# New orders of work in the start-up and in the last unit of a fused mixer and feed-forward kernel

**Profiler page.** One profiled execution on the slowest core, in us unless ns is written; L12 is line 12 of the kernel. 1 busy time (PEld: TensorE's weight loads), 2 busy tenths in 40 slices (PEclk: granted clock), 3 DMA queues, 4 the chain that ended last, 5 costly groups with the idle time before them and its releaser, 6 DMA issues. The chain is left out here.

```text
span 1612.4 us, 27350 instructions
## 1 busy us (share of the span) xinstructions
PE 1583.8 (98%) x9104; PEld 1300.3 (81%) x9104; DVE 1347.6 (84%) x1877; ACT 1220.1 (76%) x2363; POOL 1231.6 (76%) x1019
## 2 busy tenths in 40 slices
PE   8899999999999999999999999999999999999997
PEld 6678888888888888888888888888888888888764
DVE  6677798879978799787988889887998879888886
ACT  5878778787778877887877877888677877788742
POOL 4478878786887868778787878878779686877883
PEclk9999999999999999999999999999999999999999
DMA  3553324334243433333243332423324243242311
GB/s 115 190 178 99 122 73 138 109 96 125 86 141 98 122 99 99 128 99 122 81 127 119 98 122 81 156 82 115 111 86 153 81 122 98 99 146 87 132 52 47
DMA packets 87148, 178.69 MB, mean 111 GB/s; under 512 B 16480, under 2 KB 20576, under 8 KB 86624
## 3 DMA queue, kind: packets, MB, share of 16 engines
q1 hardware_dynamic: 83760, 175.72, 34.5%
q10 hardware_dynamic: 3248, 1.22, 0.3%
HBM read 172.17 MB, written 4.72 MB: 110 GB/s over the span
## 5 line engine op out<-in xcount | busy, mean ns | idle before, releaser
L505 PE MATMUL proj<-x_hi,w_hi 128*128 128x512 f32 x1160 | 462.2, 398 | 12.6 <-DVE x_lo L1274 6.9
L506 PE MATMUL proj<-x_lo,w_hi 128*128 128x512 f32 x1160 | 453.0, 390 | 0.0
L507 PE MATMUL proj<-x_hi,w_lo 128*128 128x512 f32 x1160 | 452.9, 390 | 0.0
L996 POOL TENSOR_TENSOR w_lo<-raw,w_hi 128x512 fp32r<-128x512 f32 x209 | 284.1, 1364 | 101.3 <-ACT w_hi L732 98.6
L1149 DVE SCALAR_TENSOR_TENSOR hs<-proj,uch,hs 128x511 f32<-128x511 f32 (+2 forms) x384 | 285.4, 744 | 49.0 <-ACT hs L759 44.2
L813 ACT ACTIVATE decay<-decay,tok 128x128 f32<-128x128 f32 x1024 | 312.4, 391 | 0.0
L505 PEld LDWEIGHTS proj<-x_hi,w_hi 128*128 128x128 f32 x1160 | 218.8, 189 | 59.0 <-issue 12.4
L507 PEld LDWEIGHTS proj<-x_hi,w_lo 128*128 128x128 f32 x1160 | 218.4, 188 | 46.2
L506 PEld LDWEIGHTS proj<-x_lo,w_hi 128*128 128x128 f32 x1160 | 218.9, 189 | 42.0
L1178 DVE TENSOR_TENSOR decay<-decay,cb 128x1024 f32<-128x1024 f32 x128 | 198.5, 1551 | 57.3 <-ACT decay L831 55.7
L1054 POOL TENSOR_TENSOR dh<-dh,eac 128x512 f32<-128x512 f32 x96 | 129.0, 1344 | 143.3 <-DVE eac L1209 143.3
(11 more groups left out here) (129 smaller groups left out, 3026.6 us busy)
## 6 DMA issues: line engine op xcount, KB each, us to landing
decay<-acum_d SPq DMA_DIRECT2D x128, 512.0 KB, 4.5
raw<-w_t SPq DMA_DIRECT2D x209, 256.0 KB, 3.1
eac<-eacum_d SPq DMA_DIRECT2D x192, 128.0 KB, 3.0
wo_raw<-wo_t SPq DMA_DIRECT2D x32, 256.0 KB, 4.2
c_new<-wo_t SPq DMA_DIRECT2D x32, 256.0 KB, 4.2
hs<-x_t SPq DMA_DIRECT2D x8, 256.0 KB, 5.7
acc<-x_tok SPq DMA_DIRECT2D x1, 2048.0 KB, 8.2
out<-acc SPq DMA_DIRECT2D x8, 256.0 KB, 2.0
```

The source lines that it names most:

```text
L505: nc.tensor.matmul(dst[:], w_hi[:, ws, k, :], x_hi[:, k, cols], start=(k == 0), stop=False)
L506: nc.tensor.matmul(dst[:], w_hi[:, ws, k, :], x_lo[:, k, cols], start=False, stop=False)
L507: mm = nc.tensor.matmul(dst[:], w_lo[:, ws, k, :], x_hi[:, k, cols], start=False, stop=(k == KC - 1))
L996: nc.gpsimd.tensor_tensor(w_lo[:, s].rearrange("p a b -> p (a b)"), raw[:, s, :], w_hi[:, s].rearrange("p a b -> p (a b)").bitcast(F32), A ...
```

**Old kernel.**

- time, median of 3 runs: 1613.93 us (1612.71 to 1615.13)
- time of the profiled execution: 1614.25 us, span 1612.4 us
- PE (TensorE matmul) busy: 1583.8 us, 98%
- DVE (VectorE) busy: 1347.6 us, 84%
- ACT (ScalarE) busy: 1220.1 us, 76%
- POOL (GpSimd) busy: 1231.6 us, 76%
- DMA: 178.69 MB, 111 GB/s on average
- granted TensorE clock, mean: 0.996

**Reference program.**

```python
proj = einsum('bsd,ed->bse', x, in_proj_w)            # gate | hidden, B, C | dt
hBC  = silu(causal_conv4(hBC) + conv_b)               # depthwise, 4 taps
dt   = clip(softplus(dt + dt_bias), 0, 100);  A = -exp(A_log)
A_cum = cumsum(dt * A) inside each chunk of 128 tokens
Y_diag = einsum(C, B, exp(A_cum[l] - A_cum[s]) for l >= s, hs * dt)
states = einsum(B, exp(A_cum[last] - A_cum), hs * dt), carried from chunk to chunk
Y_off  = einsum(C, carried state, exp(A_cum))
y = Y_diag + Y_off + hs * D
g = y * silu(gate);  g = g * rsqrt(mean(g*g over a group) + eps) * norm_w
x = layernorm(x + g @ out_proj_w.T)
x = layernorm(x + x @ W.T + bias + sum_n 2*w_n * (x @ A_n.T) @ B_n.T)
```

**Patch.** It reorders work at both ends of the kernel and computes the same. In the prologue, ScalarE drains both batches of the first hidden tile before it waits for the running sums; the stores of the sums and of their exponentials are issued by SyncE instead of ScalarE; later drains, the first exponential (`exps(0)`) and the first weight split come at other places; the first `eac` load is issued before the body; on GpSimd the split of the second loop tile comes ahead of the first skip. In the last unit, GpSimd takes the reciprocal root of the first layer norm one step later, at the head of the step; in steps without tiles it does `decay_hidden` ahead of `skip`, and in step 7 the root of the group norm ahead of the gating. On VectorE, the scaling for chunk 3 and the two folds of the adapter weights move, and the statistics of chunk 5 are taken in one piece.

The split of the second loop tile on ScalarE comes before the split of the output weights.

```diff
--- before.py
+++ after.py
@@ -366,7 +366,7 @@
 
         def load_eac(q, g, e, c):
 
-            wait(q, dh_ready, step(g, e, c))
+            wait(q, dh_ready, 0 if step(g, e, c) == 1 else step(g, e, c))
             for h2 in range(2):
                 src = eacum_d[c, h2, (2 * g + e) * UT:(2 * g + e + 1) * UT, :]
                 q.dma_start(eac[h2 * HD:(h2 + 1) * HD].rearrange("p a b -> p (a b)"),
@@ -414,6 +414,13 @@
             for t in PROLOGUE[2:9]:
                 load_w(None, t)
 
+            sp.wait_ge(scanned, 2)
+            sp.dma_start(acum_d.rearrange("c h l -> h c l"), sc[2].rearrange("h (c l) -> h c l", c=CHUNKS)).then_inc(acum_stored, 16)
+            sp.wait_ge(act_pre, 7)
+            for h2 in range(2):
+                sp.dma_start(eacum_d[:, h2].rearrange("c a l -> a c l"),
+                             sc[3][h2:HEADS:2].rearrange("a (c l) -> a c l", c=CHUNKS)).then_inc(eacum_stored, 16)
+            sp.dma_start(elast_d, elc[:]).then_inc(eacum_stored, 16)
             sp.wait_ge(acum_stored, 16)
             load_decay(sp, 0, 0, 0)
             load_w(None, PROLOGUE[9])
@@ -421,6 +428,7 @@
             load_w(None, PROLOGUE[10])
             load_decay(sp, 0, 0, 1)
             sp.wait_ge(eacum_stored, 48)
+            load_eac(sp, 0, 0, 1)
             for slot in range(2):
                 sp.wait_ge(unit_loaded[slot], 16)
                 load_elast(sp, slot, slot)
@@ -457,7 +465,7 @@
                 for e in range(2):
                     for c in range(8):
                         o1, e1, c1 = ahead(e, c, 1)
-                        if c1 % CPB and not (last and o1):
+                        if c1 % CPB and not (last and o1) and (g, e, c) != (0, 0, 0):
                             load_eac(sp, g + o1, e1, c1)
                         od, ed, cd = ahead(e, c, 2 if c % 2 else 4)
                         if not (last and od):
@@ -873,27 +881,20 @@
                 act.wait_ge(pe_pre, h + 1)
                 nc.scalar.activation(sc[1][:, h * SEQ:(h + 1) * SEQ], psum[:].rearrange("p a b -> p (a b)"), ACT.Copy).then_inc(dt_turned, 1)
             silus(None, [PROLOGUE[3]])
-            drain_proj(None, PROLOGUE[5], (0,))
+            drain_proj(None, PROLOGUE[5])
             act.wait_ge(scanned, 2)
-            act.dma_start(acum_d.rearrange("c h l -> h c l"), sc[2].rearrange("h (c l) -> h c l", c=CHUNKS)).then_inc(acum_stored, 16)
             v = sc[4].rearrange("p (c l) -> p c l", c=CHUNKS)
             a = sc[2].rearrange("p (c l) -> p c l", c=CHUNKS)
             act.wait_ge(dve_pre, 3)
             for c in range(CHUNKS):
                 ins = nc.scalar.activation(v[:, c, :], a[:, c, :], ACT.Exp, scale=-1.0, bias=a[:, c, P - 1:P])
             ins.then_inc(act_pre, 1)
-            drain_proj(None, PROLOGUE[5], (1,))
+            drain_proj(None, PROLOGUE[6], (0,))
             nc.scalar.activation(elc[:], a[:, :, P - 1:P].rearrange("p c o -> p (c o)"), ACT.Exp).then_inc(act_pre, 1)
             nc.scalar.activation(sc[3], sc[2], ACT.Exp).then_inc(act_pre, 1)
-            act.wait_ge(act_pre, 7)
-            for h2 in range(2):
-                act.dma_start(eacum_d[:, h2].rearrange("c a l -> a c l"),
-                              sc[3][h2:HEADS:2].rearrange("a (c l) -> a c l", c=CHUNKS)).then_inc(eacum_stored, 16)
-            act.dma_start(elast_d, elc[:]).then_inc(eacum_stored, 16)
-            drain_proj(None, PROLOGUE[6], (0,))
+            drain_proj(None, PROLOGUE[6], (1,))
             lay_tokens(1, 0)
-            drain_proj(None, PROLOGUE[6], (1,))
-            drain_proj(None, PROLOGUE[7], (0,))
+            drain_proj(None, PROLOGUE[7])
             lay_tokens(2, 2)
 
             act.wait_ge(tok_laid, 4)
@@ -902,20 +903,18 @@
                                  tok_all[:, 0:2].rearrange("p s q c h -> p s (q c h)"), ACT.Copy).then_inc(tok_here, 1)
             act.wait_ge(tok_here, 1)
             gaps(0, 0, 0)
-            drain_proj(None, PROLOGUE[7], (1,))
+            drain_proj(None, PROLOGUE[8], (0,))
+            silus(None, PROLOGUE[5:9], (0,))
+            drain_proj(None, PROLOGUE[8], (1,))
+            drain_proj(None, PROLOGUE[9])
             act.wait_ge(gap_ready, 1)
             exps(0)
-            drain_proj(None, PROLOGUE[8], (0,))
-            silus(None, PROLOGUE[5:8], (0,))
-            drain_proj(None, PROLOGUE[8], (1,))
-            silus(None, PROLOGUE[8:9], (0,))
-            drain_proj(None, PROLOGUE[9])
             silus(None, PROLOGUE[5:9], (1,))
+            act.wait_ge(w_lo_ready, PRE_TILES + 1)
+            split_hi(0, LOOP_TILES[1])
             wo_split_hi(0, 0, range(UT))
             drain_proj(None, PROLOGUE[10])
             gaps(0, 0, 2)
-            act.wait_ge(w_lo_ready, PRE_TILES + 1)
-            split_hi(0, LOOP_TILES[1])
 
             def body(g, last):
                 for e in range(2):
@@ -1038,8 +1037,8 @@
             split_both(0, LOOP_TILES[0])
             pool.wait_ge(tok_here, 1)
             decay_hidden(0, 0, 0)
+            split_lo(0, LOOP_TILES[1])
             skip(0, 0, 0)
-            split_lo(0, LOOP_TILES[1])
             pool.wait_ge(unit_loaded[0], 32)
 
             def body(g, last):
@@ -1057,6 +1056,8 @@
                             pool.wait_ge(yoff_ready, carried(g, e, c))
                             pool.wait_ge(state_ready, updates(g, e, c) - 1)
                             nc.gpsimd.tensor_tensor(state[:], state[:], bcast(elast[:, e, :, c], 2, HD), ALU.mult).then_inc(state_decayed, 1)
+                        if last and e == 1 and c >= 3:
+                            rstd_of(0, c - 3)
                         tiles = tiles_of(e, c, last)
                         for i, t in enumerate(tiles):
                             nxt = split_after(e, c, i, last)
@@ -1069,13 +1070,14 @@
                                     skip(g + off, ne, ncn)
                                     decay_hidden(g + off, ne, ncn)
                         if not tiles:
+                            if c == 7:
+                                lagged_rms(g, e, c)
                             gate_y(g, e, c)
-                            lagged_rms(g, e, c)
+                            if c < 7:
+                                lagged_rms(g, e, c)
                             if not (last and off):
+                                decay_hidden(g + off, ne, ncn)
                                 skip(g + off, ne, ncn)
-                                decay_hidden(g + off, ne, ncn)
-                        if last and e == 1 and c >= 2:
-                            rstd_of(0, c - 2)
                         if last and e == 1 and c >= 5:
                             rstd_of(1, c - 5)
                             shift_of(c - 5)
@@ -1118,6 +1120,7 @@
                 nc.gpsimd.tensor_tensor(shift[:, t:t + 1], minus_mean[:, 1, t:t + 1], rstd[:, 1, t:t + 1], ALU.mult).then_inc(shift_ready, 1)
 
             groups(body)
+            rstd_of(0, 5)
             inv_rms(G, 6)
             rstd_of(0, 6)
             rstd_of(1, 3)
@@ -1358,8 +1361,11 @@
 
 
                         lns = [(w, c - (2, 5)[w]) for w in range(2) if ffn_step and c >= (2, 5)[w]]
-                        if ffn_step and c in (1, 4, 5, 6):
+                        if ffn_step and c in (1, 2, 4, 5, 6):
                             scale_off(g, e, c + 1)
+                        if ffn_step and c == 7:
+                            ln_begin(0, 5)
+                            lns = lns[1:]
                         for ln in lns:
                             ln_stats_1(*ln)
                         dve.wait_ge(sq_ready, s + 1)
@@ -1399,13 +1405,16 @@
                             wo_split_lo(g, e, (2, 3) if (g, e) == (0, 0) else (0,))
                         if c == 1 and not ffn_step:
                             low_gated(s)
-                        if ffn_step and c in (0, 2):
+                        if ffn_step and c == 0:
                             scale_off(g, e, c + 1)
+                        if ffn_step and c == 3:
+                            fold_weight(2)
+                            fold_weight(3)
                         if ffn_step:
                             low_gated(s)
-                        if ffn_step and c in (2, 3):
-                            fold_weight(2 * c - 4)
-                            fold_weight(2 * c - 3)
+                        if ffn_step and c == 2:
+                            fold_weight(0)
+                            fold_weight(1)
                         if ffn_step and c == 1:
 
                             dve.wait_ge(ffn_loaded, 80)
```

**Predicted.** The prediction took TensorE, busy 98% of the span, to bound the kernel. About 3.5 us less from the prologue and about 3 us from the last unit, given as about 6.4 us together, led to 1607.5 us, range 1601.5 to 1613.5 us.

**Effect.** About level: a run takes 0.48% less time than it did.

The changed kernel took 1605.58 us (median of 5 runs, 1605.27 to 1606.69) where the kernel before took 1612.86 us in the same comparison (5 runs). The ratio is 0.9952, with a 95% interval of 0.9938 to 0.9967: by the ratio some 7.7 us less. The profiled execution of the changed kernel took 1606.04 us.

The account below looks back on a forecast made before the run.

Parts of the forecast that it names:

- 3.5 us expected of the start-up: Prologue: sum of 3 us from projection banks and 1.5 us from the eac load, less 1 us for the moved stores.
- 3 us of the last unit: Last unit: sum of the shorter xd_lo wait, 1 us for the centred chunk and 1 us for the clock.
- TensorE bounds the kernel, and idle time removed at either end comes off the total: Whole kernel: TensorE is busy 98% of the span, so each microsecond of its idle time removed at either end counts.
- The start-up's waits for the projection banks, 3 of 4.6 us back: Prologue: draining both halves of the first hidden tile earlier returns 3 of TensorE's 4.6 us waiting for VectorE.
- the eac wait, 1.5 us: Prologue: the first eac load, issued before the body, removes TensorE's 1.8 us wait behind VectorE's scaling; 1.5 us counted.
- One us charged for the stores moved to SyncE: Prologue: stores on SyncE delay the first decay and weight loads behind them, a loss of 1 us.
- The 2.1 us wait for xd_lo mostly goes: Last unit: GpSimd's root one step later and hidden-state scaling ahead of the skip mostly remove TensorE's 2.1 us wait.
- waits tend to move to the next engine: Last unit: a caution that removed waits may reappear at another engine; no size of its own.
- GpSimd's 24.5 us at the roots: Last unit: GpSimd stands 24.5 us at reciprocal roots, waiting for VectorE's variance, ahead of work that TensorE needs.
- The centred chunk, 1 us of 3.3: Last unit: earlier statistics of chunk 5 shorten TensorE's 3.3 us wait for the centred chunk; 1 us counted.
- The clock, 1 of 5.1 us back: Last unit: shorter gaps may keep some of the clock lost in two low stretches; 1 us counted.
- price of 3.4 + 1.7 us for the low clock: Last unit: loss in two 10 us stretches at granted clocks 0.66 and 0.83, taken as time at half speed.

**Why the prediction was right, and which of its terms were not.**

**What the time came from.** The last unit's new order is the main cause, and about two thirds of what it gave is TensorE's clock. With it alone, and the start-up as before, the kernel took 1607.99 us, 0.9961 of the kernel before (0.9947 to 0.9975), some 6.3 us less; with the start-up's new order alone it took 1611.53 us, 0.9985 (0.9976 to 0.9994), some 2.4 us less. Both together gave 1605.58 us, 0.9952. The last unit's 6.1 us in the trace are 4.1 us of clock and 2.0 us of waiting. The forecast was 1607.5 us in a range of 1601.5 to 1613.5 us, so the time and the direction were right, but the halves were weighted wrong: 3.5 us expected of the start-up and 3 us of the last unit (together 6.5 us; the forecast says 6.4). That the total came so near is in part luck: the start-up's too high sum and the last unit's too low one offset each other.

**TensorE bounds the kernel, and idle time removed at either end comes off the total.** Right. The lead that the changed kernel had at 195 us (196.7 - 194.4 = 2.3 us at the same transposes) was still 2.1 us at 1510 us, seven groups later.

**The start-up's waits for the projection banks, 3 of 4.6 us back, and the eac wait, 1.5 us.** Too low: the whole 4.6 us and the whole 1.8 us went in the trace of the changed kernel, and TensorE was 6.2 us ahead at 61 us. In two other traces with this start-up 0.3 and 0.9 us of the eac wait were left.

**One us charged for the stores moved to SyncE.** This term failed, and it named the wrong part of the reorder for the larger share. New waits of 1.07 + 1.01 + 1.99 = 4.07 us came, with a granted clock of 0.83 from 80 to 90 us behind them, about (1 - 0.83) x 10 = 1.7 us more. The clock's part differs between executions: with the start-up alone changed, waits of 0.77, 1.02 and 2.03 us left the clock at 1.00 there. The timeline of the changed kernel, GpSimd first:

```profile
63.74 0.61 POOL L1003 CAST w_hi<-raw 128x512 fp32r<-128x512 f32 x1 [3.40 <-DMA raw<-w_t]
...
68.06 0.63 ACT L740 ACTIVATE w_hi<-raw 128x512 fp32r<-128x512 f32 x1 [0.17 <-issue]
...
78.62 2.00 ACT L839 ACTIVATE decay<-decay 128x1024 f32<-128x1024 f32 x2
...
79.71 1.67 DVE L1181 TENSOR_TENSOR decay<-decay,cb 128x1024 f32<-128x1024 f32 x1 [4.26 <-ACT decay L839]
...
65.81 0.47 PE L513 MATMUL proj<-x_hi,w_hi 128*128 128x512 f32 x1 [1.07 <-issue]
...
81.48 1.41 PE L677 MATMUL p_yd<-decay,xdt 128*64 128x128 f32 x16 [1.99 <-issue]
```

The 1.07 us wait is the late weight tile: GpSimd stood 3.40 us for its DMA. The weight tiles issued between 40 and 66 us took a median of 7.6 us to land, against 4.2 us in the kernel before and 3.0 us over the whole span. The loads that the kernel before had spread now left closer together: the DMA share from 50 to 60 us was 0.93 instead of 0.62. The Trainium skill, "DMA: Bandwidth & Descriptors", section "Issuing engines are not separate DMA queues", says that DMAs from the scalar, sync and gpsimd engines end up on the same 16 DMA engines and interleave there. The traces are in line with it: the store of the sums took 3.2 us to land when ScalarE issued it and 3.2 us when SyncE did.

The 1.99 us wait is ScalarE's order. With the new order a weight split that waits for such a tile (it landed at about 68 us) stands ahead in its queue, and 12 us of other work for the first steps stand behind it, up to the exponentials that VectorE and then TensorE wait for. With only the first exponential put back, which saves two table loads, nothing was won (1605.51 us, ratio 0.9947), as ScalarE then stood 2.48 us at that split, which in the changed kernel the table loads had covered but for 0.17 us. With the split of that tile put back behind the other work too, on ScalarE and on GpSimd, the kernel took 1603.17 us, ratio 0.9927 (0.9912 to 0.9941); in its trace the wait at p_yd and the low clock were gone. How much of the late landing is due to the stores' move alone wasn't tried.

**The 2.1 us wait for xd_lo mostly goes.** It shrank, from 2.11 to 0.88 us, but this was not the wait that counted. The feed-forward product behind it also needs VectorE's folded adapter weights, and in all eight traces it starts 0.05 to 0.06 us after the second of them ends. The new order puts the folds ahead of another operation of 0.92 us, and the product starts 0.95 us sooner in its step. With GpSimd's skip put back ahead of the scaling the wait for xd_lo was 2.00 us again, the product still started 4.59 us into its step (4.58 us in the changed kernel, 5.53 us before), and the kernel took 1606.12 us, ratio 0.9944, no loss: swapping these two by itself brought nothing that can be measured. The prediction said that waits tend to move to the next engine, and here one did, but it counted on the wait in front. GpSimd's 24.5 us at the roots fell to 20.7 us only. Neither the folds nor the place of the first layer norm's root was tried by itself.

**The centred chunk, 1 us of 3.3.** The wait at step 7 fell from 2.65 to 1.24 us, 1.4 us. Two reorders make it: the group norm's root ahead of the gating, and chunk 5's statistics in one piece; 0.37 us of it was lost again at the output projection ahead of it. With both put back the kernel took 1609.52 us, ratio 0.9968, and TensorE waited 3.37 us there.

**The clock, 1 of 5.1 us back.** Mis-sized, and it is the largest error. The granted clock of the two stretches had been 0.66 and 0.83 over 10 us each, and both are 1.00 now in the trace. In step 4 the time from the start of the feed-forward product to the next step's p_yd matmuls, which has no wait of 0.1 us or more, fell from 10.43 to 8.07 us, so 2.4 us of it was clock. From the wait for the centred chunk 5 to the last norm sum it fell from 8.40 to 6.69 us, another 1.7 us. That is 4.1 us; the waits gave 0.95 us in step 4 and 1.41 - 0.37 = 1.0 us in step 7, and the sum is the 6.1 us by which the lead grew. The prediction's price of 3.4 + 1.7 us for the low clock was somewhat high for the first stretch, as 0.7 us of its slow matmuls passed while the folded weights weren't ready anyway. What it missed is that nearly all of the rest would come back.

**What stays open.** Why the clock holds or falls in step 4. With waits for xd_lo and the folded weights of 0.86 to 0.91 us and 1.05 or 1.06 us the feed-forward product behind them took 3.70 us in four traces and 5.40 us in one; with one wait of 2.00 us it took 5.34 us, and with 2.11 or 2.12 us and the old order 6.09 and 6.62 us. With the old order it was slow in both traces. But with only the last unit changed two executions of five had a mean granted clock of 1.000, and with the skip put back two of four, so the same kernel keeps the clock in one execution and loses it in the next. The size and the split of the idle time don't decide it alone, and the clock's share of the gain differs from one execution to the next.

**What to carry to other kernels.**

Where an idle time of the bounding engine is followed by a stretch of low clock, price both: shortening two waits here gave 2.0 us of waiting and 4.1 us of clock. An early win at the start of a kernel is only kept if the engines behind it keep up: look which queue has no pause after the win (ScalarE from 65 to 82 us), and don't put an instruction that waits for a DMA ahead of work that is ready. Before a wait is counted, look what else the instructions behind it need: shortening the wait for xd_lo from 2.00 to 0.88 us brought nothing, because the folded weights came no sooner.

**What the runs showed of the hardware that was not expected.**

- Short waits of the same length can leave the clock at 2.4 GHz or let it fall. In the kernel with only the last unit changed, the windows of 1 us at its first product show the fall, although TensorE was without idle time in each (behind the stretch stand the busy us of the five engines, and the third number from the end is the granted clock; 0.50 is 1.2 GHz):

```profile
1543.00:1544.00 1.00, 1.00 (x3) 0.34 (x3) 0.87 (x2) 0.97 (x4) 0.00 (x0) 0.78 0.39 150
1544.00:1545.00 1.00, 1.00 (x3) 0.48 (x2) 1.00 (x4) 1.00 (x2) 0.77 (x1) 0.50 0.39 113
...
1547.00:1548.00 1.00, 1.00 (x3) 0.38 (x2) 0.97 (x1) 0.00 (x0) 1.00 (x1) 1.00 0.00 0
```

- A table load of ScalarE took 1.28 us, and the work behind it began at once: in the changed kernel one began at 62.03 us and the exponential behind it at 63.32 us. The Trainium skill, "ScalarE: Activation LUTs", section "What ACT_TABLE_LOAD costs", gives about 1283 ns for the load and about 1380 ns for a drain, 2.66 us for every switch to a different set of functions. The load agrees with the trace; no drain of that length shows between these two instructions, and for this kernel the measured 1.28 us decides.
- The wait of TensorE for the first loop tile's weights, with the same start-up code, was 0.77, 1.07, 1.76 and 3.14 us in four traces. So the start of this kernel differed by up to 2.4 us from trace to trace with the same code.
